# A residual block's last phase: a seventh x buffer, another order of the images, halves at the end

### Which function is being tuned?

```python
out = conv3x3_decomposed(x, lsq_quantize(w1, alpha1))
out = jax.nn.relu(batchnorm(out, gamma1, beta1))     # mean and variance over the whole batch
out = conv3x3_decomposed(out, lsq_quantize(w2, alpha2))
out = batchnorm(out, gamma2, beta2)
out = jax.nn.relu(out + residual)                    # residual = x
```

### What was edited?

There is a seventh x buffer, laid over the second weights (whose allocation grows to the size of an image). It is loaded once all matmuls are done. Four of the ten images in slots come last; the other six come first and the spilled ones use only those six slots. The last two images are added, passed through ReLU and stored in halves of 28 rows. The loops of the last phase are unrolled.

```diff
-XBUFS = 6
+XBUFS = 7
+ARENA_XBUFS = 6
+KEPT = 4
+HALVED = 2
...
-        wT = [w1T, sb("w2T", [C, WEIGHTS, C], F32R)]
+        w2_base = (nc.sbuf_base + 31) // 32 * 32
+        sb("w2_arena", [C, PIX], F32)
+        wT = [w1T, nc.alloc_sbuf_tensor_at("w2T", [C, WEIGHTS, C], F32R, offset=w2_base)]
...
+        xbuf = [placed(f"xbuf{b}", PIX, F32, b * PIX)[:, :] for b in range(ARENA_XBUFS)]
+        xbuf.append(nc.alloc_sbuf_tensor_at("xbuf_w2", [C, PIX], F32, offset=w2_base)[:, :])
...
+        TURN = SLOTS - KEPT
+        FINAL = ([(2 * SPILL + q, (2 * SPILL + q) % IMAGES, None) for q in range(TURN)]
+                 + [(2 * SPILL + k % TURN, (SPILL + k) % IMAGES, k) for k in range(SPILL)]
+                 + [(2 * SPILL + q, (2 * SPILL + q) % IMAGES, None) for q in range(TURN, SLOTS)])
+
+        def parts_of(j):
+            return [(0, H)] if j < IMAGES - HALVED else [(0, H // 2), (H // 2, H)]
+
+        PARTS_BEFORE = [sum(len(parts_of(i)) for i in range(j)) for j in range(IMAGES + 1)]
+
+        def stored(j):
+            return out_stored[j % XBUFS], 16 * sum(len(parts_of(i)) for i in range(j % XBUFS, j + 1, XBUFS))
...
+            def load_residual(j):
+                sp.dma_start(xbuf[j % XBUFS], xi[FINAL[j][1]]).then_inc(res_landed[j % XBUFS], 16)
+
+            def load_y2(j):
+                sp.wait_ge(*stored(j - TURN))
+                sp.dma_start(slot(FINAL[j][0]), y2_dram[FINAL[j][2]]).then_inc(y2_landed[j % XBUFS], 16)
...
-            def phase3_load(q, i, b, spilled):
-                sp.wait_ge(added, q + (1 - XBUFS))
-                load_residual(q, b)
-                if spilled:
-                    load_y2(q, i, b)
-
-            in_lots(sp, 1, phase3_load)
...
+            sp.wait_ge(m_done, STEPS * M)
+            sp.wait_ge(chunk_done, STEPS * NC)
+            load_residual(6)
+
+            for j in range(IMAGES):
+                if j + XBUFS < IMAGES:
+                    sp.wait_ge(added, PARTS_BEFORE[j + 1])
+                    load_residual(j + XBUFS)
+                if j + TURN < IMAGES and FINAL[j + TURN][2] is not None:
+                    load_y2(j + TURN)
+            for j in range(IMAGES - XBUFS, IMAGES):
+                sp.wait_ge(*stored(j))
...
+            for j, (p, image, _) in enumerate(FINAL):
+                for n, (r0, r1) in enumerate(parts_of(j)):
+                    count = PARTS_BEFORE[j] + n + 1
+                    act.wait_ge(added, count)
+                    z = slot(p, r0, r1)
+                    nc.scalar.activation(z, z, ACT.Relu, bias=affine[:, 1, 1:2]).then_inc(final_ready, 1)
+                    act.wait_ge(final_ready, count)
+                    if j >= XBUFS and n == 0:
+                        act.wait_ge(*stored(j - XBUFS))
+                    act.dma_start(oi[image][:, r0 * W:r1 * W], z).then_inc(out_stored[j % XBUFS], 16)
...
+            back = [0] * XBUFS
+            for j, (p, _, spilled) in enumerate(FINAL):
+                b = j % XBUFS
+                dve.wait_ge(res_landed[b], 16 * (j // XBUFS + 1))
+                if spilled is not None:
+                    back[b] += 1
+                    dve.wait_ge(y2_landed[b], 16 * back[b])
+                for r0, r1 in parts_of(j):
+                    z = slot(p, r0, r1)
+                    nc.vector.scalar_tensor_tensor(out=z, in0=z, scalar=affine[:, 1, 0:1],
+                                                   in1=xbuf[b][:, r0 * W:r1 * W],
+                                                   op0=ALU.mult, op1=ALU.add).then_inc(added, 1)
```

More of the change, by code:

```diff
@@ L62, in residual_block @@
     AHEAD = 3
-    OWN_LOTS = SLOTS // XBUFS
-    DRAM_LOT = -(-SLOTS // XBUFS)
-    LOTS = IMAGES // XBUFS
     PADS = 2 * 4 + 2
@@ L89, in residual_block @@
         size = TEMPS + 4 * N
-        assert WEIGHTS * C <= PIX and 6 * TILES * W <= PIX and V_PLANE <= PIX and size >= XBUFS * PIX
+        assert WEIGHTS * C <= PIX and 6 * TILES * W <= PIX and V_PLANE <= PIX and size >= ARENA_XBUFS * PIX
         base = (nc.sbuf_base + 31) // 32 * 32
@@ L106, in residual_block @@
         m1, m3, d1, s1 = (placed(name, N, F32, TEMPS + k * N) for k, name in enumerate(("m1", "m3", "d1", "s1")))
-        xbuf = [placed(f"xbuf{b}", PIX, F32, b * PIX) for b in range(XBUFS)]
+        xbuf = [placed(f"xbuf{b}", PIX, F32, b * PIX)[:, :] for b in range(ARENA_XBUFS)]
+        xbuf.append(nc.alloc_sbuf_tensor_at("xbuf_w2", [C, PIX], F32, offset=w2_base)[:, :])
         ident = sb("ident", [C, C], BF16)
@@ L357, in _ @@
+            def load_y2(j):
+                sp.wait_ge(*stored(j - TURN))
+                sp.dma_start(slot(FINAL[j][0]), y2_dram[FINAL[j][2]]).then_inc(y2_landed[j % XBUFS], 16)
             last_step = STEPS - 1
             sp.wait_ge(m_done, IMAGES * M + 1)
-            load_residual(0, 0)
+            load_residual(0)
             sp.wait_ge(v_ready, STEPS * PAIRS)
-            load_residual(1, 1)
+            load_residual(1)
             sp.wait_ge(lo_ready, last_step * LO + 1)
             sp.wait_ge(pool_lo_ready, STEPS * PLO)
-            load_residual(2, 2)
+            load_residual(2)
@@ L369, in _ @@
             sp.wait_ge(m_done, STEPS * M)
-            load_residual(3, 3)
-            load_residual(4, 4)
+            load_residual(3)
+            load_residual(4)
             sp.wait_ge(chunk_done, STEPS * NC)
             sp.wait_ge(rows_ready, STEPS * RR)
-            load_residual(5, 5)
+            load_residual(5)
             for b in range(2):
                 sp.wait_ge(y2_stored[b], 16 * (SPILL // 2))
-            def phase3_load(q, i, b, spilled):
-                sp.wait_ge(added, q + (1 - XBUFS))
-                load_residual(q, b)
-                if spilled:
-                    load_y2(q, i, b)
@@ L385, in _ @@
-            in_lots(sp, 1, phase3_load)
-            for b in range(XBUFS):
-                sp.wait_ge(out_stored[b], 16 * len(range(b, IMAGES, XBUFS)))
+            sp.wait_ge(m_done, STEPS * M)
[7 more added lines that the diff above has]
+                    load_y2(j + TURN)
```

### Where does the old version spend its time?

The page is one execution under the profiler, slowest core; times in us unless marked ns, Lnnn a source line. Parts: engine busy times, 40 slices in busy tenths (PEclk is TensorE's granted clock), DMA queues, the critical chain, the costliest instruction groups (busy, mean ns, idle before and its releaser), DMA issues.

```text
span 1497.7 us, 19193 instructions
## 1 busy us (share of the span) xinstructions
PE 1133.3 (76%) x5802; PEld 1030.2 (69%) x5802; DVE 1126.5 (75%) x1624; ACT 854.2 (57%) x1261; POOL 296.5 (20%) x147
## 2 busy tenths in 40 slices
PE   3999999999999998699999999999999400000000
PEld 2998999999999998599999999999999400000000
DVE  7998888888888885898888888888887552222322
ACT  3556555656655555677777777777776552122222
POOL 3232222222222221222222222222222000000000
PEclk9999999999999999799999999999999755555555
DMA  4354454444452210022255544444232599999998
GB/s 165 155 190 163 183 199 181 172 172 172 188 198 86 86 43 0 1 86 86 109 190 193 194 172 172 172 181 162 86 129 72 211 429 430 432 429 430 431 430 352
DMA packets 27813, 296.88 MB, mean 198 GB/s; under 512 B 3856, under 2 KB 3856, under 8 KB 4240
## 3 DMA queue, kind: packets, MB, share of 16 engines
q1 hardware_dynamic: 22608, 245.25, 41.7%
q10 hardware_dynamic: 5184, 51.38, 8.1%
HBM read 174.59 MB, written 122.03 MB: 198 GB/s over the span
## 4 chain that ended last, share of the span: by engine, by line
issue 66%; POOL 13%; another core or an unknown queue 11%; DVE 5%; DMA 4%; POOLq 1%; ACT 0%; DVEq 0%; SPq 0%
POOL v_lo L409 13%; DVE slots L810 4%; DMA slots<-conv_spill 3%; DMA out<-slots 1%; ACT slots L565 0%; POOLq L414 0%; DVEq L810 0%; POOLq L408 0%; POOLq L77 0%; DVEq L808 0%; POOLq L409 0%; DVEq L264 0%; DVE affine L743 0%; DVE tiny L741 0%
## 5 line engine op out<-in xcount | busy, mean ns | idle before, releaser
L409 POOL TENSOR_TENSOR v_lo<-v_rows,v_hi 128x1008 fp32r<-128x1008 f32 x128 | 294.2, 2318 | 831.7 <-ACT v_hi L448 831.7
L865 PE MATMUL conv_psum<-d_hi,w2T 128*128 128x398 f32 (+2 forms) x864 | 284.7, 333 | 0.1
L865 PE MATMUL conv_psum<-d_hi,w1T 128*128 128x398 f32 (+2 forms) x864 | 284.6, 333 | 0.0
L865 PE MATMUL conv_psum<-d_lo,w1T 128*128 128x398 f32 (+2 forms) x864 | 283.3, 332 | 0.0
L865 PE MATMUL conv_psum<-d_lo,w2T 128*128 128x398 f32 (+2 forms) x864 | 283.3, 332 | 0.0
L810 DVE SCALAR_TENSOR_TENSOR slots<-slots,affine,xbuf 128x3136 f32 (+1 forms) x32 | 110.9, 3483 | 192.2 <-DMA slots<-conv_spill 187.7
L845 PE MATMUL conv_psum<-v_hi,w2T 128*128 128x512 f32 x576 | 227.7, 395 | 18.3 <-DVE v_lo L636 18.3
L845 PE MATMUL conv_psum<-v_hi,w1T 128*128 128x512 f32 x576 | 228.3, 396 | 10.1 <-DVE v_lo L636 5.5
L479 ACT ACTIVATE squares<-slots,minus_shift 128x1008 bf16 (+3 forms) x192 | 225.0, 1172 | 7.1
L845 PE MATMUL conv_psum<-v_lo,w1T 128*128 128x512 f32 x576 | 228.5, 397 | 0.0
L845 PE MATMUL conv_psum<-v_lo,w2T 128*128 128x512 f32 x576 | 228.0, 396 | 0.0
(11 more groups left out here) (74 smaller groups left out, 1490.4 us busy)
## 6 DMA issues: line engine op xcount, KB each, us to landing
conv_spill<-slots SPq DMA_DIRECT2D x44, 1568.0 KB, 6.1
slots<-conv_spill SPq DMA_DIRECT2D x44, 1568.0 KB, 21.0
xbuf<-in_x SPq DMA_DIRECT2D x32, 1568.0 KB, 56.4
out<-slots ACTq DMA_DIRECT2D x32, 1568.0 KB, 11.7
slots<-in_x SPq DMA_DIRECT2D x31, 1568.0 KB, 8.9
slots<-in_L_conv_w SPq DMA_DIRECT2D x2, 576.0 KB, 9.8
slots<-in_x SPq DMA_DIRECT2D x1, 1036.0 KB, 8.4
slots<-in_x SPq DMA_DIRECT2D x1, 532.0 KB, 9.3
```

The costliest lines, as they stand in the source:

```text
L409: nc.gpsimd.tensor_tensor(pair_window(1, k), pair_rows(k), pair_window(0, k).bitcast(F32), ALU.subtract).then_inc(pool_lo_ready, 1)
L865: last = nc.tensor.matmul(bank_run(CHUNK_BANK[j], r1 - r0), w[:, kh * 3 + kw, :], run(d_plane[half], r0 - WINO + 1, r1 - WINO + 1, kw - 1) ...
```

### What were the times without the change?

| | |
|---|---|
| time, median of 3 runs | 1502.94 us (1502.04 to 1503.12) |
| profiled execution: its own time / its span | 1499.78 us / 1497.7 us |
| PE, VectorE, ScalarE, GpSimd busy | 76%, 75%, 57%, 20% |
| DMA | 296.88 MB, mean 198 GB/s |
| last matmuls of phase 2 | about 1178 us |
| first and last add of x | start at 1186.2 and 1485.7 us |

### Did it help?

The edit saved 0.62% of the run time.

| | before | after |
|---|---|---|
| median (range) | 1502.49 us (1501.32 to 1503.12, 4 runs) | 1492.26 us (1492.18 to 1494.73, 4 runs) |
| ratio to before, 95% interval | | 0.9938 (0.9926 to 0.9950) |
| profiled execution: own time / span | 1499.78 / 1497.7 us | 1492.18 / 1490.3 us |
| first add of x starts | 1186.2 us | 1187.5 us |
| first add to end of span | 311.5 us | 302.8 us |

The account below looks back on a forecast made before the run. The stretch after the convolutions was taken as bound by DMA, with gains only where its engines stand still. The sum -3.7 + 0.4 - 5.0 = -8.3 us gave 1494.6 us, range 1492.0 to 1498.5.

Parts of the forecast that it names:

- A flat 430 GB/s inside the phase: Last phase: DMA holds 430 GB/s until the last load, a transfer costs 3.73 us, and the change leaves the bytes alike.
- The seventh load fits into the idle stretch: Ahead of the last phase: the seventh x load waits only for the last matmuls and fits there whole, about -3.7 us.
- 0.4 us off for a slower restart of the queue: Start of the last phase: the queue waits for the first output before going on with x, costing up to 0.4 us.
- The hole before the last store closes nearly: End of the last phase: of 5.6 us lost before the last store, the change wins back 5 us.
- the stores that are waiting when the last x lands: End of the last phase: some 6 us of stores should wait then, against 3.6 us until the last image's first half is ready.
- Halves: Last image: its first half is ready after 1.74 + 1.46 + 0.4 = 3.6 us, which waiting stores should cover.
- Kept images: End of the load queue: three x loads follow the last spilled image while stores of four or five images fill the queue.
- The rival: six slots starve the queue: Spilled images: loads wait for stores, the queue runs dry 0.6 us on each of 22, +13 us, about 1508 us; chance 0.04.
- Loops: Last phase: the loops on VectorE and ScalarE that go are hidden, so no gain was counted for them.

### Why was the prediction right?

The last phase moves the same 86 images either way (32 of x, 22 spilled ones, 32 outputs) and is bound by DMA, so a change of order can only fill time in which the DMA engines stand still. Two such holes were filled, the first for the most part, and that is the main cause of the outcome: from the first add to the end the phase fell from 311.5 to 302.8 us, 8.7 us less. The seventh x load, issued at 1179.96 us, filled most of the idle stretch ahead of the first output store: without that load and its buffer the phase took 307.1 us, 4.3 us more. The new order of the load queue, in which the last spilled image comes three x loads before the end, filled the hole before the last store: without kept images and halves the phase took 304.1 us with this order and 308.6 us with each spilled load right behind its x, as in the kernel before. The forecast was 1494.6 us with a range of 1492.0 to 1498.5; the median was 1492.26, near the lower end.

**A flat 430 GB/s inside the phase, whatever the order.** Right: 430 GB/s before and 429 after from 1300 to 1400 us. In the Trainium skill, "DMA: Bandwidth & Descriptors", the section "Where 436 GB/s comes from" derives 435 GB/s from the 16 ports of SBUF, and by that rule the trace agrees. The same section says that for transfers between HBM and SBUF the HBM side binds at about 358, which it gets as half of what one stack gives to two cores; this case's trace shows 430 with just that kind of transfer on one core alone, and the measurement decides.

**The seventh load fits into the idle stretch, 3.7 us.** Right. Taking the buffer away cost 4.3 us of phase (the median was 1496.97 us); keeping the buffer but loading it only after the first add cost 5.2 us, so what counts is when it is loaded and not how many buffers there are. The windows around the first add put 3.9 us of the 4.3 at the start of the phase; the other 0.5 us stands at its end, and its cause is open. The load did not end before the first add: it landed 9.7 us after its issue, some 2 us after that add had started and 1.4 us before the next load was issued. The sum had 0.4 us off for a slower restart of the queue. Between 10 and 30 us after the first add the changed kernel moved 425 GB/s against 429, worth 0.2 us; the cost is of that order, and it was not isolated.

**The hole before the last store closes nearly, 5 us.** Right in size. The hole of 5.5 us is gone, and in the last 15 us of the span the changed kernel moved 379 GB/s against 237, which is 5.0 us at 430 GB/s. With six x buffers, order, halves and unrolled loops together gave 4.4 us. One term behind the 5 us was off, that for the stores that are waiting when the last x lands: it was put at about 6 us. The last x landed at 1474.84 us, and 5.89 MB of transfers were still to come, until about 1488.7; that is 13.8 us, less 3.7 us for the last image itself: 10 us of waiting stores. It did not change the sum, because 6 us would have covered the 3.6 us until the first half is ready as well. The last x landed 18.1 us after the last spilled image. In this time the load queue moved 4.37 MB (10.2 us at 430 GB/s) and the store queue 3.37 MB (7.9 us), while the stores of four images, 14.9 us of transfers, were issued, so that the backlog grew by 7 us. The Trainium skill, "DMA: Bandwidth & Descriptors", section "Queues, rings and completion order", says that each DMA engine takes turns between the queues that have work, a packet at a time; the trace agrees as far as loads and stores both moved on in that stretch.

**Halves.** The forecast counted on them for the last image (3.6 us from landing to the first store instead of 6.8), and the changed kernel did not need them. With 10 us of stores waiting, 6.8 us are covered as well: with whole images the phase took 302.9 us and the median was 1492.41. They gave 1.0 us, in one trace each and not in the medians, in a kernel that keeps no image for the end.

**Kept images.** The forecast put the closed hole down to three x loads behind the last spilled image. This is what the runs single out: with no image kept, but spilled images loaded ten ahead and x seven ahead, the phase took 303.1 us (304.1 with whole images); with the same images, whole, and each spilled load issued right behind its x, as in the kernel before, it took 308.6 us and the hole was back. Keeping four images for the end is one way to that order; it was 0.3 us better than the other in one trace each, and the medians (1492.26 and 1493.50 us) have ratios whose intervals overlap.

**The rival: six slots starve the queue, 1508 us.** It did not happen. The rate stayed at 429 GB/s, and ten slots in rotation were not faster than six (303.1 against 302.8 us).

**Loops.** They were called hidden, and nothing in the runs speaks against it: a kernel with unrolled loops and the seventh buffer, but the old order of loads, gained 2.9 us in the phase, less than the buffer alone accounts for. The loops were not changed by themselves.

What stays open: the ratio stands for 9.3 us (7.5 to 11.1) and the traces for 8.7 us in the phase. The difference lies inside the interval and the start of the phase varies by 2.8 us between traces; no run took the two apart.

### What carries over to other kernels?

In a stretch that is bound by DMA, list the times when the engines stand still and ask which load could be issued into each; a buffer laid over data that is no longer needed is worth about the transfer that it moves there (3.7 us here, and 3.9 us measured around the start of the phase). At the end, issue the loads that have to wait until a tile is stored well before those that do not, so that several of the latter come last in the queue. Here these were three x loads; stores queued up beside them and covered the arithmetic of the last tile. Once that backlog (10 us here) is longer than add plus ReLU of a whole tile (6.4 us, or 6.8 us until its store can begin), splitting the tile gives nothing.

### What did the runs show of the hardware?

One core moved 429 to 430 GB/s for 240 us on end with reads and writes of HBM mixed, and with six or seven x buffers, and with either order of the loads, the rate from 1300 to 1400 us was 429 or 430. A store queue and a load queue with work in both were served side by side: in 18.1 us of the changed kernel the loads moved 4.37 MB and the stores 3.37 MB. A half image (128x1568) took VectorE 1.85 us where half of a whole one would be 1.74, and ScalarE 1.60 where that would be 1.45.
